# Spreading the maximum items of attention one by one between the score matmuls

## The edit

In even steps the scores of head A, the first item, the scores of head B and the second item follow one another, and then the values. In odd steps one item comes before the scores and one behind them. The mask matmul of each head follows that head's two score matmuls at once, and no longer comes behind the scores of both heads. The order of items, units and values among themselves is as before, and so are all buffers and the other engines' code.

```diff
-            def scores(pair, u):
+            def scores(pair, u, heads=(A, B)):
 
                 b, j = UNIT[u]
-                if j == 0:
-                    ...
-                of, v = unit_before(pair, u, 2)
-                wait(pe, probs_done, pair.count(UNITS, u - 1))
+                if heads[0] == A:
+                    ...
+                    wait(pe, probs_done, pair.count(UNITS, u - 1))
                 c0 = min(first_column(b, j), BLOCK - SMALLEST_N)
                 keys = slice(P * j, P * (j + 1))
-                for h in (A, B):
+                for h in heads:
                     to = st_ps[u % 2][:, h, :]
                     pe.matmul(to[:, c0:BLOCK], kx[pair.parity][h][:, keys], ...)
                     mm = pe.matmul(to[:, c0:BLOCK], ky[pair.parity][h][:, keys], ...)
-                if j >= PER_BLOCK * b:
-
-                    c0 = first_column(b, j)
-                    for h in (A, B):
-                        mm = pe.matmul(st_ps[u % 2][:, h, c0:c0 + P], mask_16[:, :], ident_16[:, :],
-                                       start=False, stop=True, skip_group_check=True)
-                mm.then_inc(scores_done, 1)
+                    if j >= PER_BLOCK * b:
+                        d0 = first_column(b, j)
+                        mm = pe.matmul(to[:, d0:d0 + P], mask_16[:, :], ident_16[:, :], start=False, stop=True,
+                                       skip_group_check=True)
+                if heads[-1] == B:
+                    mm.then_inc(scores_done, 1)
...
             def step(pair, s):
                 now, u = at_step(pair, s)
-                found = items_at(pair, s)
+                items = items_at(pair, s)
                 if u % 2:
-                    for of, k in found:
+                    for of, k in items[:1]:
                         item(of, k)
-                if now.exists:
-                    scores(now, u)
-                if not u % 2:
-                    for of, k in found:
+                    if now.exists:
+                        scores(now, u)
+                    for of, k in items[1:]:
+                        item(of, k)
+                else:
+                    if now.exists:
+                        scores(now, u, (A,))
+                    for of, k in items[:1]:
+                        item(of, k)
+                    if now.exists:
+                        scores(now, u, (B,))
+                    for of, k in items[1:]:
                         item(of, k)
                     for ago in (2, 1):
                         of, v = unit_before(now, u, ago)
```

More of the change, by code:

```diff
@@ L593, in item @@
                           ).then_inc(max_made, 1)
-            def scores(pair, u):
+            def scores(pair, u, heads=(A, B)):
                 b, j = UNIT[u]
-                if j == 0:
-                    wait(pe, drained["k"], pair.count(BLOCKS, b + 1))
-                    wait(pe, qy_in[b % 2], pair.count(2 * QY_DMAS, (b // 2 + 1) * QY_DMAS))
-                of, v = unit_before(pair, u, 2)
-                wait(pe, probs_done, pair.count(UNITS, u - 1))
+                if heads[0] == A:
+                    if j == 0:
+                        wait(pe, drained["k"], pair.count(BLOCKS, b + 1))
+                        wait(pe, qy_in[b % 2], pair.count(2 * QY_DMAS, (b // 2 + 1) * QY_DMAS))
+                    wait(pe, probs_done, pair.count(UNITS, u - 1))
                 c0 = min(first_column(b, j), BLOCK - SMALLEST_N)
                 keys = slice(P * j, P * (j + 1))
-                for h in (A, B):
+                for h in heads:
                     to = st_ps[u % 2][:, h, :]
```

## The computation

```python
# x: (1, 2048, 128), 16 heads of 64, causal
def attn(x, Wq, Wk, Wv, Wo, bo):
    q, k, v = ...                                   # x @ Wq, x @ Wk, x @ Wv, by head
    logits = jnp.einsum('nhid,nhjd->nhij', q, k) * scale
    logits = logits + causal                        # -1e9 above the diagonal
    attn = jax.nn.softmax(logits, axis=-1)
    out = jnp.einsum('nhij,nhjd->nhid', attn, v)
    return out @ Wo + bo
x = x + attn(layernorm(x), ...)
x = x + ffn(layernorm(x), ...)                      # 128x128 ternary weight, quantised input
```

## The kernel as it stood

| | |
|---|---|
| median of 3 runs | 988.09 us |
| the profiled execution | 985.89 us |
| its span in the profile | 984.1 us |
| TensorE busy | 891.4 us (91%) |
| VectorE busy | 654.8 us (67%) |
| ScalarE busy | 419.1 us (43%) |
| GpSimd busy | 610.3 us (62%) |
| mean granted TensorE clock | 0.969 |

### Its profile

How to read it: one execution, slowest core, us unless ns; L and a number is a source line. 1 busy time by engine, 2 the same in 40 slices (tenths; PEclk the granted TensorE clock), 3 DMA queues, 4 the chain that set the end, 5 groups by cost and what they waited for, 6 DMA issues and landing times.

```text
span 984.1 us, 14916 instructions
## 1 busy us (share of the span) xinstructions
PE 891.4 (91%) x4185; PEld 520.8 (53%) x4185; DVE 654.8 (67%) x1656; ACT 419.1 (43%) x605; POOL 610.3 (62%) x334
## 2 busy tenths in 40 slices
PE   4777999989998999989998999989999999997883
PEld 2543555555564555645655555545655555554542
DVE  7557766686647666686557666587656876667785
ACT  2431544345543444345543444334543444443451
POOL 6523578647685478656675386856676577766450
PEclk9998999999998999999999899999999999999995
DMA  3100120011000111110101111010101111100000
GB/s 88 33 22 2 35 58 31 22 31 33 12 6 21 35 44 44 22 31 22 23 1 24 36 36 53 13 39 22 23 1 23 25 44 43 23 12 1 22 1 21
DMA packets 27926, 26.49 MB, mean 27 GB/s; under 512 B 11200, under 2 KB 19136, under 8 KB 27328
## 3 DMA queue, kind: packets, MB, share of 16 engines
q1 hardware_dynamic: 27840, 25.46, 10.4%
HBM read 3.28 MB, written 1.05 MB: 4 GB/s over the span
## 4 chain that ended last, share of the span: by engine, by line
PE 77%; DVE 13%; issue 5%; ACT 3%; DMA 0%; POOL 0%; DVEq 0%; ACTq 0%; POOLq 0%
PE o_ps L634 24%; PE max L591 14%; PE st L607 11%; PE st L610 11%; PE misc L564 3%; PE misc L543 3%; DVE part_max L847 2%; PE misc L511 2%; PE st L616 1%; PE misc L513 1%; PE misc L512 1%; PE misc L524 1%; DVE o_norm L838 1%; DVE qx_a L799 1%; ACT qx_a L705 1%
## 5 line engine op out<-in xcount | busy, mean ns | idle before, releaser
L1117 POOL TENSOR_TENSOR acc<-acc,probs 128x1024 f32<-128x1024 f32 (+4 forms) x256 | 504.9, 1972 | 186.2 <-ACT probs L737 173.4
L737 ACT ACTIVATE probs<-st 128x1024 f32<-128x1024 f32 (+1 forms) x320 | 282.0, 897 | 365.4 <-PE st L610 196.0
L847 DVE TENSOR_REDUCE part_max<-max 128x1 f32<-128x512 f32 x384 | 254.9, 685 | 112.1 <-PE max L591 110.1
L634 PE MATMUL o_ps<-probs,v 128*64 128x512 f32 (+3 forms) x1280 | 274.0, 549 | 0.7 <-ACT recip L772 0.7
L634 PEld LDWEIGHTS o_ps<-probs,v 128*64 128x64 f32 x1280 | 78.2, 137 | 128.3 <-issue 99.3
L1113 POOL TENSOR_TENSOR acc<-probs 128x1024 f32<-128x1024 f32 (+2 forms) x32 | 70.4, 2201 | 112.3 <-ACT probs L737 112.3
L852 DVE TENSOR_REDUCE part_max<-max 128x1 f32<-128x256 f32 (+1 forms) x188 | 77.0, 409 | 37.7 <-PE max L591 37.7
L855 DVE CUSTOM_DVE_ANT_0 junk<-max,mask_qk 128x128 f32<-128x128 f32 x252 | 71.4, 283 | 16.8 <-issue 15.9
L607 PE MATMUL st<-qx_a,kx_0a 128*128 128x512 f32 (+2 forms) x160 | 65.2, 408 | 5.5 <-issue 5.5
L607 PE MATMUL st<-qx_a,kx_1a 128*128 128x512 f32 (+2 forms) x160 | 66.3, 414 | 1.4 <-ACT probs L737 1.4
L591 PE MATMUL max<-kx_0a,qx_a 128*128 128x512 f32 (+2 forms) x158 | 54.5, 416 | 9.9 <-DVE part_max L847 8.1
(11 more groups left out here) (159 smaller groups left out, 1405.0 us busy)
## 6 DMA issues: line engine op xcount, KB each, us to landing
v<-xn SPq DMA_DIRECT2D x4, 1024.0 KB, 4.7
kx_0a<-kx_0a SPq DMA_DIRECT2D x16, 128.0 KB, 2.2
kx_0b<-kx_0b SPq DMA_DIRECT2D x16, 128.0 KB, 2.3
qy_0a<-qx_a SPq DMA_DIRECT2D x16, 128.0 KB, 2.2
qy_0b<-qx_b SPq DMA_DIRECT2D x16, 128.0 KB, 2.3
qy_1a<-qx_a SPq DMA_DIRECT2D x16, 128.0 KB, 2.2
qy_1b<-qx_b SPq DMA_DIRECT2D x16, 128.0 KB, 2.3
kx_1a<-kx_1a SPq DMA_DIRECT2D x16, 128.0 KB, 2.3
```

The source lines that it names most:

```text
L634: mm = pe.matmul(o_ps[HEAD * h:HEAD * (h + 1), c0:BLOCK], v_sb[pair.parity][:, j, HEAD * h:HEAD * (h + 1)], probs[u % RING][:, h, c0:BLOCK ...
L737: act.activation(probs[u % RING][:, :, c0:BLOCK], st_ps[u % 2][:, :, c0:BLOCK], ACT.Exp, scale=SCALE).then_inc(probs_done, 1)
L847: dve.tensor_reduce(part_max[:, b, row, ch:ch + 1], logits[:, :], AX.X, ALU.max).then_inc(max_taken, 1)
L1117: pool.tensor_tensor(to[:, :, c0:BLOCK], to[:, :, c0:BLOCK], probs[u % RING][:, heads, c0:BLOCK], ALU.add).then_inc(acc_pool, 1)
```

## Timing with the edit

New time over old: 1.0185, so slower.

The kernel after takes 1005.13 us (median of 4, 1003.88 to 1007.98) against 987.0 us (985.5 to 989.51) on the same chip: a ratio of 1.0185, with a 95% interval of 1.0153 to 1.0217. The profiled executions have spans of 984.1 us before and 1002.1 us after, at the same mean granted clock of 0.969.

The account below looks back on a forecast made before the run. TensorE was taken to bound the kernel where the change acts, busy about 95%. From 988 us, minus 18 for waits and plus 11 for masks, came 981 to 982; predicted 982 us, range 969 to 997.

Parts of the forecast that it names:

- gain of 18 us: TensorE's waits before maximum items: spreading them wins 0.2 to 0.4 us in some 60 steps, about 18 us.
- cost of 11 us from single masks: 128 diagonal units: a pair of masks becomes two single ones, up to 128 x 0.09 = 11 us.
- strongest risk: VectorE late by a whole event, waits back in full, masks' 11 us remain: about 998 us; slower by over 0.5%: 0.28.
- price of VectorE's work starting later: Where VectorE's whole queue is late, the waits only move; no cost in us of its own was given.
- step on VectorE: Item banks: with scores between items, the fourth comes at least 0.7 us later and finds its bank free.
- other side: Item waits: they move from the fourth item to the second and come back in full, about 998 us.
- shorter gap: Before the second item: less distance to the item ahead, an extra cost on top of the returning waits, not sized.

## Afterwards

### Why the kernel became slower, and where the prediction failed

The prediction was wrong: it forecast 982 us in a range of 969 to 997 us, and the kernel took 1005 us. It saw a gain of 18 us from spreading the items (the matmuls that VectorE reduces to row maxima), a cost of 11 us from single masks, and as its strongest risk 998 us. Two steps failed: the gain did not come, and the price of VectorE's work starting later was put at nothing, where the spread cost 11.6 us.

**The main cause.** The change costs 18.1 us: some 7.6 us by collisions of VectorE with GpSimd, 6.8 us by single masks, and some 4 us by waits in short steps. The spread of the items alone, which brings the first and the last of these, costs 11.6 us (ratio 1.0117, interval 1.0079 to 1.0155). With only the even steps spread, the kernel takes the same time as before (0.9999, 0.9971 to 1.0028), so the cost comes with the odd steps. In an odd step the second item now follows the scores, so VectorE gets it later by the four score matmuls, 0.9 us at 0.23 us each. VectorE's work behind that item starts later too: the transposes and the division of a block's sums, and the weight split. GpSimd's add of the next probabilities has begun by then. The division then takes up to 2.9 us instead of 0.69 (18 of 32 over 1.5 us instead of 9), the cast of the weights 2.4 instead of 0.25 us. With GpSimd's adds cut to 8 columns in both kernels the gap falls from 18.1 to 10.5 us, and the division takes 0.69 us in the kernel after as well. With the division alone replaced by a one-input transpose, the kernel after gets 5 us faster. The Trainium skill, "SBUF — State Buffer", section "Who interferes with whom", says that a VectorE instruction with two SBUF inputs contends with a GpSimd instruction that reads SBUF, and that the one that comes second is blocked until the first is done. The traces agree: an add of 2.36 us that starts 0.01 us ahead of the division delays it by 2.2 us. One that starts 0.26 us behind its start does not, and is itself the longer one, with 2.66 us.

**What the step on VectorE missed.** The prediction counted when an item's bank comes free, and took the durations of VectorE's own work as fixed. It did not ask what runs on GpSimd when that work comes later. That GpSimd and VectorE disturb each other could be read before: the median of the division was 695 ns and its greatest 2860.

**What the gain of 18 us was worth.** The prediction took the weight load's idle time before the items, 95.5 + 24.4 us, as partly lost time. That part fell by 17 us, almost the forecast amount, but the idle time before the items for which the profile shows no wait rose by 16.5 us (25.9 to 42.4), so the sum stayed at 145 us. TensorE's own idle time for the items stayed at 30 us. In this the prediction's other side, by which the waits only move and come back in full, was nearer. The time between the starts of matmuls is what counts.

**The rest of the spread's cost**, some 4 us, lies by the traces in short diagonal steps, where two items two apart are separated by one item and four score matmuls of 256 columns with their masks. An item on the diagonal needs a reduction, a masked reduction and a read, 0.7 us together, so the next but one waits 0.2 us or more. This was seen in the traces (0.31 us from a pair of masks to the item instead of 0.10) and not isolated by a run of its own. In the fourth pair of heads, three such places take 4.47, 3.69 and 5.30 us from values to values (from one multiplication of probabilities with v to the next) with the spread alone, and 4.30, 3.48 and 5.07 us with only the even steps spread. That is 0.6 us for a pair, an estimated 5 us for eight. The prediction named this shorter gap in its other side, but gave it no size.

**Many collisions cost nothing.** In the first, third and fifth pairs the collisions of two divisions add 0.4 and 0.5 us from values to values, and none with the transpose in their place. In the second, fourth and sixth pairs the same divisions take 2.7 to 2.9 us as well and add nothing. Why was not looked into. In most pairs the cast of the weights collides in the kernel after and not before, and the time between the values around it hardly changes, since other operations collide there in both kernels. Only in the seventh pair does the stretch grow, by 3.5 us (7.42 to 10.88), and with GpSimd's adds cut it takes 7.00 us. A part of the 3.5 us is slow matmuls behind the wait, as shown further below. There VectorE's cast and subtraction each wait for one of two adds. The kernel after, VectorE, GpSimd and TensorE:

```profile
773.55 4.85 POOL L1124 TENSOR_TENSOR acc<-acc,probs 128x1024 f32<-128x1024 f32 x2 [0.77 <-ACT probs L744]
773.64 2.42 DVE L897 CAST w_split<-w_raw 128x256 fp32r<-128x256 f32 x1
...
776.10 2.58 DVE L899 TENSOR_TENSOR w_split<-w_raw,w_split 128x256 fp32r<-128x256 f32 x1
...
778.83 0.47 PE L511 MATMUL misc<-xT_hi,w_split 128*128 128x512 f32 x1 [2.77 <-DVE w_split L899]
```

**The masks.** The prediction forecast up to 11 us, as 0.09 us in 128 units on the diagonal (a unit is both heads' scores for 128 keys), where its rows show 0.08; the masks alone cost 6.8 us (ratio 1.0069, 1.0040 to 1.0098). The mechanism was right, a matmul behind a short mask takes 0.08 us more. The term was too large because it counted two single masks as dear as a pair: a pair takes 0.10 us to the next start, a single one 0.04 us, so a unit loses 0.06 us, an estimated 8 us in all. By the Trainium skill, "TensorE: Matmul & The Clock Gate", section "LDWEIGHTS (loading the stationary operand)", a load takes the number of weight columns over 1.2 ns, an estimated 107 ns for 128. The trace agrees for the mask's own bf16 weights (0.10 us) and not for those of the f32 score matmul behind it, whose load is shown with 0.19 to 0.20 us. That this load lies bare behind a mask fits the 0.20 us to the next start, but no run tried it alone.

**The even steps.** An item placed between the two heads' scores can hold up the second head's scores while VectorE is late: the idle time before it grew from 0.90 to 1.28 us after the projection of the queries, 0.35 us for each pair. Elsewhere the spacing wins some of it back (3.59 to 3.48 us at a pair's end), and in the kernel's time no cost is left, so this half of the change is neutral.

### What to carry to other kernels

Before the order on one engine is changed, list which operations of the others start later by it, and on what they then collide: a VectorE operation with two SBUF inputs that ran just ahead of a long GpSimd add can take four times as long when it comes just behind its start. A cast can be held up likewise. An operation with a median of 0.7 us and a maximum of 2.9 us in the profile is the sign of it. On an engine that works in order, put matmuls that wait for nothing ahead of the one that may wait, and count the distance between starts, not the part of the weight load's idle time that is put down to one releaser, as what waits cost.

### What the runs showed of the hardware

- A cast from f32 to fp32r of 256 columns took 0.25 us alone and 2.4 us behind the start of a GpSimd add; reductions of 512 columns from PSUM took 0.65 to 0.69 us in both kernels, whatever GpSimd did.
- Between 774 and 779.8 us, where TensorE idled 2.77 us for the weight split, the granted clock was 1.00; in the 2.7 us behind it, it was 0.58, and then 0.84. Score matmuls of 384 columns stood 0.32 us apart there (780.31 to 780.63) instead of 0.17. 0.58 is near the lower of the clock's two levels, 1.2 and 2.4 GHz. So behind this wait came a stretch of slow matmuls. The kernel before has the like in its fourth pair: an item waits 2.41 us until 430.94, and the clock is 0.51 in the 3.3 us from 430.9 on. With GpSimd's adds cut the same place has no such wait, and the clock is 1.00 (417 to 424). The two go together in these traces; no run changed the wait alone. Busy times by stretch, the clock is the first of the last three columns:

```profile
774.00:779.80 5.80, 2.99 (x12) 0.97 (x11) 5.77 (x4) 0.97 (x2) 4.26 (x2) 1.00 0.02 1
779.80:782.50 2.70, 2.56 (x9) 1.77 (x10) 2.66 (x5) 1.46 (x3) 0.00 (x0) 0.58 0.13 30
782.50:786.00 3.50, 3.50 (x18) 2.32 (x18) 2.30 (x7) 2.27 (x4) 2.02 (x2) 0.84 0.29 70
```

- With GpSimd's adds cut to 8 columns, the kernel before takes 953 us instead of 988 to 990 us, so taking most of these adds away, on an engine that is busy 62% of the time, gains 36 us. Some 4 us of it lie in each of three stretches where a subtraction and a division on VectorE are both held up, with the slow matmuls behind them.
